# Four-block transformer kernel: ScalarE copies both turned inputs before the table load and the roundings, more zero products, an earlier output projection, and epsilon inside the variance statistics

### What is the reference?

```
x = x + xattn0(layernorm(x), ctx)   # 16 heads of 8, causal, softmax, output projection WO + bO
x = x + ffn0(layernorm(x))          # router silu(t@rw1)@rw2, top 2 of 8 experts; expert: silu(t@ew1[e]+eb1)@ew2[e]+eb2; plus t
x = x + xattn1(layernorm(x), ctx)   # 16 heads of 8, rotary twice on q and k, no mask
x = x + ffn1(layernorm(x))          # gates over 16 experts; q,k,v = sum_e w[e]*(t@proj[e]); attention; output sum_e w[e]*(o@proj_o[e])

def layernorm(x, eps=1e-05):
    return (x - mean(x)) / sqrt(var(x) + eps)
```

### Which lines change?

- Block 1 to 2: ScalarE loads the Silu table between its two copies of the turned attention output; then come both rounded copies, both whole copies, and all four roundings after them.
- Start: six zero products instead of four, and three more behind the first mask.
- Block 1 attention: the waits for the second tile's queries and keys stand behind `turn_max(0)` instead of ahead of it.
- Epsilon: for the first six norms `bn_aggr` reads a third tuple (count 0, mean 0, sum of squares 128 x 1e-5) so that the variance holds epsilon already, and GpSimd's addition falls away. The last two norms keep it.
- Block 2: the turned shares and the bias product come one expert earlier.
- Block 2 to 3: fewer zero products (4, 2, 2 become 2, 1, 0), and both tiles are turned before the query products.
- Block 3 to 4: `project_o` of tile 1 comes before the turn of tile 0; its residual addition and moments stand before `shares(0, 0)`, and `normed` before `shares(0, 1)`.

```diff
@@ -105,6 +108,11 @@
 def highs_until(c):
 
     return sum(high_engine(n) == high_engine(c) for n in range(c + 1))
+
+
+def with_eps(m):
+
+    return m < 3 * B
 
 
 def count_to(order, b, e):
@@ -163,7 +171,7 @@
     table = sb("table", [128, B])
     sn, sig, simsq, simn = sb("sn", [128, E1]), sb("sig", [128, E1]), sb("sim_sq", [128, E1]), sb("sim_norm", [128, E1])
 
-    stat, mv, rstd = sb("stat", [128, B, 6]), sb("mv", [128, B, 2]), sb("rstd", [128, B])
+    stat, mv, rstd = sb("stat", [128, B, 9]), sb("mv", [128, B, 2]), sb("rstd", [128, B])
     t = sb("t", [128, B, D])
     tT, th, tl = sb("tT", [128, T]), sb("tT_high", [128, T], F32R), sb("tT_low", [128, T], F32R)
 
@@ -325,8 +333,10 @@
                 pool.wait_ge(var_r, m + 1)
                 if m == 0:
                     pool.wait_ge(ones_set, 3)
-                link(pool.tensor_scalar(rstd[:, b:b + 1], mv[:, b, 1:2], EPS, None, ALU.add))
-                pool.tensor_tensor(rstd[:, b:b + 1], rstd[:, b:b + 1], mhalf[:, 0:1], ALU.pow).then_inc(rstd_r, 1)
+                of = mv[:, b, 1:2] if with_eps(m) else rstd[:, b:b + 1]
+                if not with_eps(m):
+                    link(pool.tensor_scalar(of, mv[:, b, 1:2], EPS, None, ALU.add))
+                pool.tensor_tensor(rstd[:, b:b + 1], of, mhalf[:, 0:1], ALU.pow).then_inc(rstd_r, 1)
 
             def low(c):
                 whole, h, l, _ = chunk(c)
@@ -435,8 +445,8 @@
                 b = m % B
                 if m == 0:
                     dve.wait_ge(x_in, 16)
-                link(dve.bn_stats(stat[:, b, :], x[:, b, :]))
-                dve.bn_aggr(mv[:, b, :], stat[:, b, :]).then_inc(var_r, 1)
+                link(dve.bn_stats(stat[:, b, 0:6], x[:, b, :]))
+                dve.bn_aggr(mv[:, b, :], stat[:, b, 0:9 if with_eps(m) else 6]).then_inc(var_r, 1)
 
             def normed(m):
                 b = m % B
@@ -538,8 +548,12 @@
                     rest(p, 0)
                     rest(p, 1)
                 else:
+                    residual(n + 1)
                     normed(B * p)
-
+                    moments(B * p + 1)
+
+            link.on(dve.memset(stat[:, :, 6:8], 0.0))
+            link(dve.memset(stat[:, :, 8:9], D * EPS))
             dve.memset(wkp[:], 0.0).then_inc(zeros_dve, 1)
             dve.memset(wqp[0][:], 0.0).then_inc(zeros_dve, 1)
             for b in range(B):
@@ -612,7 +626,7 @@
                 weighted(e)
                 if 2 < e < 3 + len(HIGHS_DVE[1]):
                     high(HIGHS_DVE[1][e - 3])
-                if e == E0 - 2:
+                if e == E0 - 3:
                     dve.wait_ge(eb2_r, 1)
                     dve.wait_ge(sum_r, B * (e + 1))
                     dve.tensor_tensor(x[:], M[1][:, 0:B * D].rearrange("p (b d) -> p b d", d=D), x[:], ALU.add).then_inc(based_r, 1)
@@ -725,10 +739,8 @@
 
             rest(3, 0)
             shares(0, 0)
-            residual(B + 1)
-            moments(3 * B + 1)
+            normed(3 * B + 1)
             shares(0, 1)
-            normed(3 * B + 1)
             shares(0, 2)
             for m, e in enumerate(BY_DVE[0]):
                 add(0, e)
@@ -829,19 +841,18 @@
                 exps(n + 1, range(PER))
                 pv_copy(n + 1)
                 ot_copy(n)
+                if layer == 0:
+                    act.wait_ge(table_in, 1)
+                    act.activation(table[:], ebase[:], ACT.Silu).then_inc(table_in, 1)
                 ot_copy(n + 1)
                 if layer:
                     return
-                th_copy(p, 0)
-                for c in chunks[1][0:1]:
+                for b in range(B):
+                    th_copy(p, b)
+                for b in range(B):
+                    tT_copy(p, b)
+                for c in chunks[1]:
                     high(c)
-                act.wait_ge(table_in, 1)
-                act.activation(table[:], ebase[:], ACT.Silu).then_inc(table_in, 1)
-                tT_copy(p, 0)
-                for c in chunks[1][1:]:
-                    high(c)
-                th_copy(p, 1)
-                tT_copy(p, 1)
 
             act.wait_ge(zeros_dve, 2)
             slots_of(wkp, attn[0][:, 0:D], kv0_in)
@@ -875,7 +886,7 @@
                     v_copy(B + 1)
                 if e == 6:
                     kd_copy(1)
-                if e == 4:
+                if e == 3:
                     act.wait_ge(wturn_r, 1)
                     act.activation(wT[:], M[1][0:E0, 0:T].rearrange("p (b s) -> p b s", s=S), ACT.Copy).then_inc(wT_r, 1)
             act.activation(sig[:], gates, ACT.Exp, scale=-1.0).then_inc(sig_exp, 1)
@@ -1093,6 +1104,8 @@
                 n, p = layer * B, 2 * layer + 1
                 if layer == 0:
                     turn_max(n)
+                    pe.wait_ge(q1_r, 2)
+                    pe.wait_ge(kd_r, 2)
                     mask(0, 1, (0, 1, 2, 3))
                     scores(n + 1).then_inc(s_r, 1)
                     mask(1, 0, (1, 2, 3))
@@ -1128,10 +1141,11 @@
                 keep_clock(2, bank[0])
 
             pe.wait_ge(warm_set, 1)
-            keep_clock(4, bank[0])
+            keep_clock(6, bank[0])
             pe.wait_ge(identb_set, 1)
             pe.wait_ge(maskb_set, 2)
             mask(0, 0, (0, 1, 2, 3))
+            keep_clock(3, bank[7])
             for b in range(B):
                 project_v0(b)
             pe.wait_ge(ident_set, 1)
@@ -1143,8 +1157,6 @@
             turn_t(0, 1)
             project_k0(1)
             project_q(1)
-            pe.wait_ge(q1_r, 2)
-            pe.wait_ge(kd_r, 2)
             attention(0)
             turn_o(1)
             project_o(1)
@@ -1207,13 +1219,13 @@
                     turn_k1(1)
                 if e >= LAG:
                     down(e - LAG)
-                if e == 4:
+                if e == 3:
 
                     pe.wait_ge(w_r, 1)
                     for b in range(B):
                         mm = pe.transpose(M[1][0:E0, b * S:(b + 1) * S], ex[:, b, 0:E0], ident)
                     mm.then_inc(wturn_r, 1)
-                if e == 6:
+                if e == 5:
                     pe.wait_ge(wT_r, 1)
                     pe.wait_ge(eb2_in, 16)
                     for b in range(B):
@@ -1223,15 +1235,14 @@
 
             for b in range(B):
                 bias_q(b)
-            keep_clock(4, U[0])
+            keep_clock(2, U[0])
             pe.wait_ge(based_r, 1)
             pe.wait_ge(sum_r, B * E0)
             turn_t(2, 0)
-            keep_clock(2, U[0])
-            project_q(B)
+            keep_clock(1, U[0])
             turn_t(2, 1)
-            keep_clock(2, U[0])
-            project_q(B + 1)
+            for b in range(B):
+                project_q(B + b)
             scores(B).then_inc(s_r, 1)
             pe.wait_ge(q1_r, B + 2)
             attention(1)
@@ -1305,8 +1316,9 @@
 
             turn_o(B + 1)
             keep_clock(1, bank[0])
+            project_o(B + 1)
+            keep_clock(2, bank[0])
             turn_t(3, 0)
-            project_o(B + 1)
             keep_clock(2, bank[0])
             logits(0)
             product(0, 0)
```

### What did one profiled run look like?

One profiled execution on the slowest core, in us unless ns is written; L12 is line 12 of the kernel. 1 busy time (PEld: TensorE's weight loads), 2 busy tenths in 40 slices (PEclk: granted clock), 3 DMA queues, 4 the chain that ended last, 5 costly groups with the idle time before them and its releaser, 6 DMA issues.

```text
span 112.2 us, 2451 instructions; the slowest of 8 cores (109.9 to 112.2 us)
## 1 busy us (share of the span) xinstructions
PE 93.8 (84%) x866; PEld 73.5 (66%) x866; DVE 70.3 (63%) x206; ACT 53.6 (48%) x136; POOL 61.2 (55%) x111
## 2 busy tenths in 40 slices
PE   6897968998949989999998769949797599899960
PEld 1296845564418979999686436527795498798860
DVE  4422758244603483568738872438899979899892
ACT  5032190682492976749055076323555123574640
POOL 7572169301786299835899920063438507264670
PEclk9999999999995999999999999999999769999999
DMA  2937899999700000000000000000000000000000
GB/s 80 211 148 127 211 367 242 305 316 355 324 12 6 0 0 0 6 0 0 0 0 6 0 6 0 0 0 0 0 6 0 3 0 0 0 0 0 6 23 23
DMA packets 2765, 7.80 MB, mean 70 GB/s; under 512 B 313, under 2 KB 1473, under 8 KB 2626
## 3 DMA queue, kind: packets, MB, share of 16 engines
q1 hardware_dynamic: 2610, 7.52, 22.0%
q10 hardware_dynamic: 144, 0.13, 0.3%
HBM read 7.52 MB, written 0.13 MB: 68 GB/s over the span
## 4 chain that ended last, share of the span: by engine, by line
PE 48%; DVE 33%; issue 8%; POOL 5%; ACT 3%; DVEq 0%; POOLq 0%
DVE neg_max L474 8%; PE banks L1186 6%; PE banks L1041 5%; PE banks L78 4%; PE banks L79 3%; PE banks L1025 3%; PE banks L80 3%; PE banks L967 3%; PE banks L1032 3%; PE banks L1070 2%; DVE qkv L688 2%; PE banks L1079 2%; PE banks L1012 2%; POOL rstd L329 2%; DVE x_res L716 2%
## 5 line engine op out<-in xcount | busy, mean ns | idle before, releaser
L334 POOL TENSOR_TENSOR proj_qkv_low<-proj_qkv,proj_qkv_high 128x384 fp32r<-128x384 f32 x16 | 15.8, 1013 | 4.0 <-ACT proj_qkv_high L771 4.0
L78 PE MATMUL banks<-proj_qkv_high,tT_high 128*128 128x256 f32 (+1 forms) x40 | 13.8, 345 | 2.2 <-DVE qkv L688 2.0
L79 PE MATMUL banks<-proj_qkv_low,tT_high 128*128 128x256 f32 (+1 forms) x40 | 12.7, 318 | 0.0
L810 ACT ACTIVATE probs<-banks 128x512 f32<-128x512 f32 x16 | 8.3, 604 | 9.3 <-PE banks L1041 9.3
L80 PE MATMUL banks<-proj_qkv_high,tT_low 128*128 128x256 f32 (+1 forms) x40 | 12.6, 316 | 0.0
L328 POOL TENSOR_SCALAR rstd<-mv 128x1 f32<-128x1 f32 x8 | 1.8, 225 | 19.0 <-DVE mv L439 19.0
L474 DVE TENSOR_REDUCE neg_max<-banks 128x16 f32<-128x2048 f32 x4 | 9.2, 2290 | 4.5 <-PE banks L1041 4.5
L78 PEld LDWEIGHTS banks<-proj_qkv_high,tT_high 128*128 128x128 f32 x40 | 8.2, 206 | 2.9 <-DVE qkv L688 2.4
L967 PE MATMUL banks<-warm 128*128 128x512 bf16 x28 | 9.2, 416 | 1.1 <-POOL warm L345 1.1
L901 ACT ACTIVATE scaled<-banks,ex 128x384 f32<-128x384 f32 (+1 forms) x11 | 5.8, 530 | 7.8 <-PE banks L80 7.8
L1186 PE MATMUL banks<-ew,hidden 128*128 128x128 f32 x64 | 8.3, 277 | 0.5 <-ACT vaug L786 0.5
(11 more groups left out here) (205 smaller groups left out, 253.3 us busy)
## 6 DMA issues: line engine op xcount, KB each, us to landing
proj_qkv<-in_proj_qkv SPq DMA_DIRECT2D x4, 768.0 KB, 14.4
ew<-in_ew SPq DMA_DIRECT2D x4, 512.0 KB, 8.7
proj_o<-in_proj_o SPq DMA_DIRECT2D x1, 1024.0 KB, 18.5
attn<-in_attn SPq DMA_DIRECT2D x1, 384.0 KB, 11.0
attn<-in_attn SPq DMA_DIRECT2D x2, 128.0 KB, 4.0
rows<-in_rows SPq DMA_DIRECT2D x1, 140.0 KB, 7.5
x_res<-in_x ACTq DMA_DIRECT2D x1, 128.0 KB, 3.2
ctx<-in_ctxT SPq DMA_DIRECT2D x1, 128.0 KB, 3.0
```

The costliest lines, as they stand in the source:

```text
L78: pe.matmul(out, ah, bh, start=first, stop=False)
L79: pe.matmul(out, ah, bl, start=False, stop=False)
L334: pool.tensor_tensor(l, whole, f32(h), ALU.subtract).then_inc(w_low, 1)
L810: act.activation(probs[b][:, j], G[b][:, j, :].rearrange("p (q s) -> p q s", s=S), ACT.Exp, scale=SCALE).then_inc(exp_r, 1)
```

### What were the times without the change?

| | |
|---|---|
| time, 3 runs | 114.22 us (114.17 to 114.46) |
| profiled execution: its own time / span of its slowest core (core 1) | 113.94 us / 112.2 us |
| spans of the 8 cores | 109.9 to 112.2 us |
| busy: PE, DVE, POOL, ACT | 84%, 63%, 55%, 48% |
| chain that ended last, by engine | PE 48%, DVE 33%, issue 8%, POOL 5%, ACT 3% |
| GpSimd's epsilon addition (L328) | 225 ns mean, 8 times |
| rounding of weights on ScalarE (L771) | 521 ns mean, 13 times |
| low part on GpSimd (L334, 128x384) | 1013 ns mean, 16 times |

### What did the forecast say?

TensorE's own order and its waits were taken to bound the kernel where the change acts. Terms of +0.6, -0.3, -1.9, -0.8, -0.5 and -0.8 us sum to -3.7 us: 110.5 us, range 108.7 to 112.6, chance of faster 0.93.

### Faster or slower?

Change in run time: -3.2%.

The changed kernel took 110.51 us (109.76 to 110.59, 4 runs), the kernel before 114.19 us beside it; the ratio is 0.968, with an interval of 0.964 to 0.973. Every ratio here goes by fast runs alone, which leaves out, among others, runs over 1.5% above the fastest of their kernel. The profiled execution took 110.59 us, and its slowest core has a span of 108.7 us (before 112.2).

What follows compares the result with a forecast made beforehand.

Steps and rivals of the forecast that it cites:

- the earlier start of `up(0)`: Block 1 to 2: with the copies first, `up(0)` starts at 32.2 us, and epsilon takes off 0.3 more; -1.9 us together.
- the clock and the router behind it: Block 2: products no longer at the lower clock, router sooner, but GpSimd's low parts end later; -0.8 us, not 1.3.
- Given back to GpSimd: Block 2: GpSimd's four low parts (1.01 us each) end later than the router wants its power; counted within the -0.8 us.
- Blocks 2 to 3: Between the query products: two zero products less (0.59 us with overlap); -0.5 us.
- The start: Kernel start: five more zero products at about 0.47 us, some inside waits for data, some at the higher clock; +0.6 us.
- The wait behind the first turn: Block 1 attention: `turn_max(0)` off the path; -0.3 us.
- Blocks 3 to 4: Tile 1's residual addition and moments move into a VectorE wait; normed 1.8 us sooner, only VectorE's own work counts; -0.8 us.
- The strongest case against: Zero products cost 2.3 us, later roundings 2 us, lower clock mid-block 2 another 2 us: 116 us; chance of slower 0.04.

### Why was the prediction right in its sum and not in all its terms?

The forecast was 110.5 us, out of a sum of -3.7; measured were 110.51 us and -3.68. The terms agree less well than the sum.

**The main cause: ScalarE's order between blocks 1 and 2.** Forecast were -1.9 us for the earlier start of `up(0)`, the first expert product of block 2, and -0.8 for the clock and the router behind it. This step held in direction, and its two parts came out otherwise. Before, a 1.28 us table load and three roundings stood ahead of ScalarE's rounded copy of tile 1, which `up(0)` waits for through its low part; the roundings of the slowest core:

```profile
31.89 1.34 ACT L771 ACTIVATE proj_qkv_high<-proj_qkv 128x384 fp32r<-128x384 f32 x3
```

The stretch from the last residual addition of block 1 to the router went from 9.64 to 6.81 us in the median of eight cores. With ScalarE's old order put back in the changed kernel the ratio to the kernel before went from 0.968 to 0.996: some 3.1 of the 3.7 us. The start of `up(0)` came 2.28 us sooner (5.70 to 3.42 us behind that addition, in every core): 1.0 by the load moved, 1.0 by the roundings behind the copies, 0.3 by epsilon in the statistics (from the residual addition of tile 1 to its turn 2.38 us before and 2.09 after). From `up(0)` to the router it took 3.94 us in the median before and 3.38 after, 0.56 less where 0.8 were forecast. Where the clock held before, on one core, it was 2.80: the later roundings now stand ahead of another ScalarE copy, for which TensorE idles 0.57 us. (With the load alone moved it was 3.18 at the full clock, as that copy then waited for VectorE; so at most 0.2 us are the roundings' own.) So at the full clock the whole stretch fell by 1.7 us (8.49 to 6.81), of which the roundings' 0.8 is half given back behind the router, as told below. The whole time doesn't tell the load from the roundings: in the kernel before, the load alone moved gave 0.984 on two runs of four, the whole new order 0.987.

In the changed kernel the table load ran from 25.04 to 26.32 us, 1.28 us; the copy before it had ended at 25.02 and the next activation began at 26.33. The ScalarE page of the Trainium skill (ScalarE: Activation LUTs, What ACT_TABLE_LOAD costs) gives 1283 ns for a load, and the trace agrees. It adds about 1380 ns of draining for a switch; here 1.31 us lie between the activations around the load, and the measurement decides.

**The clock.** Forecast was that the products of block 2 no longer run at the lower clock. In the profile of the changed kernel the granted clock fell in none of eight cores there, and before in seven. As a rule that is too strong: the new order alone, in the kernel before, still had the fall in four cores, and three variants of the changed kernel with the same order of copies had it in two, three and two. A fall is likely or less likely, and where it lies differs from core to core in one and the same program. With the new order it costs mostly 0.8 us up to the router (7.6 against 6.81; 2.3 in one core, where it fell at 28 us), of which 0.36 comes back behind it, since the router then comes after GpSimd's low part; with the old order 0.7 to 1.7 us (9.20 to 10.14 against 8.49). The parts don't add up: the new copies alone gave 1.5 us and all the rest alone 0.5, together 3.7. A likely reason, though no run shows it by itself, is the clock: with a part alone it fell between 50 and 60 us in four and in five cores of eight, with the whole change in two.

The first maxima came at 9.83 to 12.00 us before, by core, with the same instructions. TensorE: Matmul & The Clock Gate, a page of the Trainium skill (What's actually happening), says that the same kernel counts different numbers of slow products depending on the phase of the activity monitor at its start, and the spread agrees with that. The arrival of the first weights differs between cores too (ScalarE's first copy of them began at 3.81 to 5.61 us), so the phase is not shown to be the whole of it.

**Given back to GpSimd.** The prediction said that GpSimd's four low parts would end later than the router wants its power (GpSimd's, of the difference of the two largest scores). They did, at 35.12 us; but what it cost came through VectorE: a subtraction of 128x2 numbers took 0.51 us and not 0.16, until the low part was done. The stretch behind the router was 0.36 us longer. With the low parts moved behind the power both went back, 0.16 and 14.78 us. As 14.78 is also the stretch of the kernel before, the share product one expert earlier, in the same stretch, was worth nothing there. The page SBUF — State Buffer of the Trainium skill (Who interferes with whom) has this: a VectorE instruction with two inputs in SBUF contends with a GpSimd instruction that reads SBUF, over the port pair they share, which is an exclusive lock. The trace agrees: 0.50 to 0.53 us in all eight cores of the changed kernel, and 0.16 in all eight with the low parts moved away.

**Blocks 2 to 3: the term that was mis-sized.** Forecast were -0.5 us, by counting two zero products between the query products. Measured were -1.18 in cores at the full clock (7.46 to 6.28), and +1.18 with TensorE's old order put back there. Between the query products 0.75 us went: the turn of tile 1 and the wait for its copy, which the zero products only filled. The other 0.43 us are two zero products fewer ahead of the first turn, whose input was already there; the forecast left them out. The zero products beside a wait for a copy cost nothing.

**The start: forecast +0.6 us for five more zero products.** In the profiles of the two kernels the first maxima came 0.27 us later in the median, and with the extra ones taken out again 0.34 sooner; over all eight profiled kernels, four with each start, it is 0.5 (10.24 and 10.74 us, 32 cores each), so the term was nearly right. The whole time didn't show it (0.966 without, 0.968 with, intervals overlapping).

**The wait behind the first turn: a third of the size.** Forecast were -0.3 us, since the turn of the maxima (0.30 us) left the path; from the first to the second maxima 5.32 us became 5.23. The masks began some 0.1 us sooner after the maxima (3.13 and 3.04 us), because they wait in both kernels for VectorE's second copy of the keys, which ends 2.9 us after the maxima begin.

**Blocks 3 to 4: right, then given back.** Forecast were -0.8 us for VectorE's residual addition and moments of tile 1, moved into a wait; measured -0.81 from the residual addition to the first expert addition. Behind it 0.28 and 0.15 us came back in the median. There the clock fell in eight cores of eight, before in five, and the stretch takes 12.95 us without a fall and 13.8 to 14.2 with one, so a core whose clock had held lost more than the 0.81. Over all profiles it is no accident: in the three kernels with the old step between blocks 3 and 4 the clock fell there in 9 cores of 24, in the five with the new one in 39 of 40. The five include one with the old zero products at the start (7 of 8), one with ScalarE's old order (8), one with the old order between blocks 2 and 3 (8) and one with the low parts later (8), so none of these four is needed for it. The step itself, the first turn, epsilon and the earlier share product are left, and were not tried one by one.

So the sum fitted because the errors cancelled, which is luck. By the medians of the two profiles, too cautious by some 1.0 us: blocks 2 to 3 by 0.7, the start by 0.3. Too hopeful by some 0.9: the wait behind the turn by 0.2, the router with its give-back by 0.2 (-2.83 and +0.36 against -2.7), the give-back in block 4 by 0.4. The stretches' medians add up to -3.85 us; the time of a run is that of its slowest core, whose span fell by 3.5 (112.2 to 108.7) with the clock's fall at 52 us in it. The strongest case against, 116 us by later roundings, full price for the zero products and a lower clock in block 2, was true in its first part alone, at 0.36 us behind the router and at most 0.2 ahead of it.

### What carries over to other kernels?

Look at what an engine does between the arrival of a tile and its copy: a table load belongs where that engine waits anyhow, and work for later stages behind the copies that the next stage waits for. A zero product ahead of work whose input is there costs its full length; beside a wait for a copy it costs nothing, and moving the wait out of the path is what pays. Cut the timelines of all cores at the same instructions, and of more than one profile, since one core's clock hides or invents a microsecond. Read a part tried alone with the clock beside it: it may show half its worth.

### What did the runs show of the hardware?

- The granted clock fell to 0.50 (1.2 GHz) at different places on different cores of one run; in the two-microsecond stretch ahead of a fall TensorE was sometimes busy for nearly all of it (1.98 of 2 us between 28 and 30 us in the changed kernel with the old copies, whose clock fell between 30 and 32).
- In the first 3.5 us the record says 1.00 while zero products take 0.43 us each, twice what they take later: there the durations tell the rate.
- From 82 to 94 us the clock fell in 39 cores of 40 in the kernels with the new step between blocks 3 and 4, and in 9 of 24 in those with the old one.
- A GpSimd subtraction of 128x384 numbers held up a VectorE subtraction of 128x2 numbers, which took 0.52 us instead of 0.16.
